# Three chained stages kept with features on partitions, the token scale carried, the squares summed on GpSimd

### Which function is being tuned?

```python
def cond(x, W, A, Bm, scalings, adapter_idx):            # x: (4, 512, 512)
    delta = (x @ A[adapter_idx].T) @ Bm[adapter_idx].T * scalings[adapter_idx]
    return x @ W.T + delta

def ffn(x, ...):
    amp = sigmoid(x @ amp_w + amp_b)
    ph = tanh(x @ ph_w + ph_b) * pi
    h = (cos(ph) + sin(ph)) * amp
    for l in range(2):
        e = h @ ent_w[l] + ent_b[l]
        h = layer_norm(h + e @ ent_pw[l] + ent_pb[l], ln3_g[l], ln3_b[l])
        t = einsum('bsd,pdf->pbsf', h, path_w[l]) + path_b[l][:, None, None, :]
        mod = cos(phase[l]) + sin(phase[l])
        h = layer_norm(h + (t * mod[:, None, None, :]).sum(0), ln4_g[l], ln4_b[l])
    return h

out = x + ffn(cond(x, ...), ...)
```

### Which lines change?

Stages 0 to 2 now have features on partitions: the stage's matrix is the stationary operand and the whole batch of 512 tokens moves, so the result is in the form that the next stage reads, and the transposes are gone. The per-token factor lies along the free axis there. It isn't applied in stages 0 to 2: the activations stay unscaled, the bias is multiplied by a carried scale `tau` (one row of 512 tokens, spread over the partitions), and the recursion `sum_sq = sum_sq * EPS + squares` keeps the norm. ScalarE squares each tile into SBUF, VectorE adds one of the squares and GpSimd the others, a plain fp32 matmul with ones sums over partitions, and ScalarE's Sqrt with three VectorE operations makes `tau`. For stage 3, whose tokens are on partitions, 4 pairs of one-column matmuls give the sum. The next batch's slices are spread over three places (`FILL`), after stages 0, 1 and 2. In batch 0 the two last tiles of the stage 2 matrix are finished between the output tiles of stage 0. GpSimd's share of the bias sums in the first part goes to VectorE. In the last batch, which has no slices to put between stages, the first two tiles of a stage are taken in two parts with the norm's matmul between them. The input of batches 2 and 3 is loaded to another buffer.

```diff
@@ -188,8 +192,6 @@
         lo_done = sem("lo_done")
         step_done = sem("step_done")
...
                                             None, ALU.mult).then_inc(path_b_set, 1)
 
-            part, total = path_t[:, 0, :], path_t[:, 1, :]
-            own.inc(nc.gpsimd.memset(total, 0.0), pool)
...
-            for n, k in enumerate(POOL_ACC):
-                pool.wait_ge(raw_in[k % RING], raw_value(k))
-                own.inc(nc.gpsimd.tensor_scalar(part, raw_slot[k % RING][:, D:2 * D], col[:, ENT_B + k:ENT_B + k + 1],
-                                                None, ALU.mult), pool)
-                nc.gpsimd.tensor_tensor(total, total, part, ALU.add).then_inc(pool_acc, 1)
-                pool.wait_ge(pool_acc, n + 1)
-            pool.wait_ge(acc_done, acc_value(FT))
-            nc.gpsimd.tensor_tensor(bias[:, 0, :], bias[:, 0, :], total, ALU.add).then_inc(pool_joined, 1)
...
+            def scale_chain(n, tiles, done):
                 c, one = slice(n, n + tiles), slice(0, tiles)
...
                 own.inc(nc.gpsimd.tensor_tensor(corr[:, c], var[:, c], newton_a[:, one], ALU.mult))
...
+                nc.gpsimd.tensor_tensor(rstd[:, c], root[:, c], var[:, c], ALU.mult).then_inc(done, 1)
+
+            def carried_scale(b):
+
+                pool.wait_ge(rho_in, b + 1)
+                scale_chain(2 * NT, NT, rho_done)
+
+            def token_scale(b, i):
+                n = 3 * NT + i
+                c = slice(n, n + 2)
+                pool.wait_ge(sq_done, b * NT + i + 2)
+                own.inc(nc.gpsimd.tensor_tensor(var[:, c], sumsq[:, c], eps_sum[:, 0:2], ALU.add), pool)
+                scale_chain(n, 2, r_done)
...
+            def square_add(b, st, m):
+
+                n = st * KT + m
+                pool.wait_ge(squared, b * 12 + n + 1)
+                pool.wait_ge(added, sums(b, st, m) - 1)
+                nc.gpsimd.tensor_tensor(sum_sq, sum_sq, squares[n % 2], ALU.add).then_inc(added, 1)
+
             def batch(b, with_next):
...
+                square_add(b, 0, 2)
+                square_add(b, 0, 3)
+                pool.wait_ge(res_in, b * 16 + 16)
+                for i in range(NT):
+                    nc.gpsimd.tensor_tensor(res[:, i, :], res[:, i, :], gb[:, 1, :],
+                                            ALU.add).then_inc(res_done, 1)
+                for st in (1, 2):
+                    for m in range(1, KT):
+                        square_add(b, st, m)
+                carried_scale(b)
+                token_scale(b, 0)
                 if with_next:
+                    token_scale(b, 2)
...
+                act.wait_ge(stage_done, (n + 1) * KT)
+                act.wait_ge(acc_done, acc_value(L * FT if st == 2 else FT))
+                nc.scalar.activation(bias[:, st, :], bias[:, st, :], ACT.Copy,
                                      accum_out=rowsum[:, 16 + st:17 + st]).then_inc(bias_sum, 1)
...
             stage_high(2, 0)
             stage_high(2, 1)
-            stage_tile(2, 2)
-            stage_tile(2, 3)
...
-            def z_high(b, st, i):
-                t = st * NT + i
-                act.wait_ge(t_mm, b * 12 + t + 1)
-                nc.scalar.activation(z_h[:, :, i * P:(i + 1) * P],
-                                     bank[TURN_BANK + t % 2][:, :].rearrange("p (k t) -> p k t", k=KT),
-                                     ACT.Copy).then_inc(zhi, 1)
...
+            def z_high(b, st, m):
+                act.wait_ge(v_done, b * 16 + st * KT + m + 1 + NT)
+                nc.scalar.activation(feature_h[st + 1][:, m, :], work[:, m, :], ACT.Copy).then_inc(zhi, 1)
+
+            def square(b, st, m):
+
+                n = st * KT + m
+                if n >= 2:
+                    act.wait_ge(added, sums(b, (n - 2) // KT, (n - 2) % KT))
+                elif b:
+                    act.wait_ge(added, sums(b - 1, 2, 2 + n))
+                nc.scalar.activation(squares[n % 2], work[:, m, :], ACT.Square).then_inc(squared, 1)
+
+            def feature_tile(b, st, m):
+                z_high(b, st, m)
+                square(b, st, m)
+
+            def norm_root(b, st):
+
+                act.wait_ge(norm_mm, b * 3 + st + 1)
+                nc.scalar.activation(tau, bank[NORM_BANK][:, :], ACT.Sqrt).then_inc(tau_root, 1)
+
+            def token_square(b, i):
+                n = 3 * NT + i
+                act.wait_ge(added, sums(b, 2, KT - 1))
...
+            def batch(b, with_next):
+                if b == 0:
+                    bias_rows(2)
+                    act.wait_ge(llo, KT)
+                if with_next:
+                    for k in range(KT):
+                        x_high(b + 1, k)
+                for m in range(KT):
+                    feature_tile(b, 0, m)
+                    if b == 0 and m in (1, 2):
+                        stage_tile(2, m + 1)
+                if b == 0:
+                    bias_rows(3)
+                if with_next:
+                    p_high(b + 1, bank[P_BANK])
...
+                    for s in FILL[0]:
+                        next_gate(b, s)
+                norm_root(b, 0)
+                for m in range(KT):
+                    feature_tile(b, 1, m)
+                if with_next:
+                    for s in FILL[1]:
+                        next_gate(b, s)
+                norm_root(b, 1)
+                for m in range(KT):
+                    feature_tile(b, 2, m)
+                    if with_next and m < 2:
+                        turn_sin(b + 1, 2 * m, turn)
...
-                if l == 0 and k in POOL_ACC:
-                    return
...
+            def feature_out(b, st, m):
+
+                n = st * KT + m
                 dve.wait_ge(y_mm, b * 16 + n + 1)
+                column = bias_col[:, st, m:m + 1]
                 if st == 0:
-                    dve.wait_ge(out_done, b * NT + i + 1)
-                    nc.vector.tensor_tensor(work[:, i, :], bank[Y_BANK + i][:, :], bias[:, st, :],
+                    dve.wait_ge(out_done, b * NT + m + 1)
+                    if b == 0 and m >= 2:
+                        dve.wait_ge(stage_done, 3 * KT + m + 1)
+                    nc.vector.tensor_scalar(work[:, m, :], bank[Y_BANK + m][:, :], column, None,
                                             ALU.add).then_inc(v_done, 1)
                 else:
-                    dve.wait_ge(r_done, b * 8 + (n - NT) // 2 + 1)
-                    nc.vector.scalar_tensor_tensor(work[:, i, :], bank[Y_BANK + i][:, :], rstd[:, n - NT:n - NT + 1],
-                                                   bias[:, st, :], ALU.mult, ALU.add).then_inc(v_done, 1)
-
...
+                    dve.wait_ge(squared, b * 12 + n - KT + 1)
+                    dve.wait_ge(zlo, b * 12 + n - KT + 1)
+                    dve.wait_ge(tau_done, b * 2 + st)
+                    nc.vector.scalar_tensor_tensor(work[:, m, :], tau, column, bank[Y_BANK + m][:, :],
+                                                   ALU.mult, ALU.add).then_inc(v_done, 1)
+
+            def square_add(b, st, m):
+
+                n = st * KT + m
+                dve.wait_ge(squared, b * 12 + n + 1)
+                if st == 0 and m == 1:
+                    dve.wait_ge(norm_mm, b * 3)
+                    last = nc.vector.scalar_tensor_tensor(sum_sq, squares[0], KT * EPS, squares[1], ALU.add, ALU.add)
+                elif m == 0:
+                    dve.wait_ge(norm_mm, b * 3 + st)
+                    last = nc.vector.scalar_tensor_tensor(sum_sq, sum_sq, EPS, squares[n % 2], ALU.mult, ALU.add)
+                last.then_inc(added, 1)
+
+            def z_low(b, st, m):
+                dve.wait_ge(zhi, b * 12 + st * KT + m + 1)
+                nc.vector.tensor_tensor(feature_l[st + 1][:, m, :], work[:, m, :],
+                                        feature_h[st + 1][:, m, :].bitcast(F32), ALU.subtract).then_inc(zlo, 1)
+
+            def feature_tile(b, st, m):
+                feature_out(b, st, m)
+                if m == (2 if st == 0 else 1):
+                    square_add(b, st, m - 1)
+                z_low(b, st, m)
+
+            def norm_tau(b, st):
+
+                dve.wait_ge(tau_root, b * 2 + st + 1)
+                own.inc(nc.vector.reciprocal(tau_q, tau), dve)
+                own.inc(nc.vector.tensor_tensor(tau_q, bank[NORM_BANK][:, :], tau_q, ALU.mult), dve)
+                nc.vector.tensor_tensor(tau, tau, tau_q, ALU.add).then_inc(tau_done, 1)
+
+            def carried_sum(b):
+
+                dve.wait_ge(norm_mm, b * 3 + 3)
+                nc.vector.tensor_copy(var[:, 2 * NT:3 * NT], bank[NORM_BANK][:, 0:NT]).then_inc(rho_in, 1)
+
+            def token_out(b, i):
+                n = 3 * NT + i
+                dve.wait_ge(y_mm, b * 16 + n + 1)
+                dve.wait_ge(rho_done, b + 1)
+                dve.wait_ge(squared, b * 12 + 2 * KT + i + 1)
+                dve.wait_ge(zlo, b * 12 + 2 * KT + i + 1)
```

(208 more changed lines are left out.)

203 lines of the change are left out of this document (77 added, 126 removed).

### What did one profiled run look like?

How to read it: one execution, slowest core, us unless ns; L and a number is a source line. 1 busy time by engine, 2 the same in 40 slices (tenths; PEclk the granted TensorE clock), 3 DMA queues, 4 the chain that set the end, 5 groups by cost and what they waited for, 6 DMA issues and landing times.

```text
span 441.4 us, 5574 instructions
## 1 busy us (share of the span) xinstructions
PE 430.8 (98%) x1990; PEld 351.5 (80%) x1990; DVE 243.5 (55%) x329; ACT 229.4 (52%) x432; POOL 145.7 (33%) x294
## 2 busy tenths in 40 slices
PE   8999999999999999999999999999999999999993
PEld 7888887888887886788887778888778888878882
DVE  4776798685396766541246643124674404464456
ACT  5726543785974775343932633583253458233351
POOL 3291294120130007411017553001864300287321
PEclk9999999999999999999999999999999999999998
DMA  8673647484173400000004300000520000022002
GB/s 272 246 285 110 227 165 235 148 284 145 50 244 117 185 1 1 1 0 0 1 24 157 131 0 1 0 1 25 189 98 0 2 0 1 0 95 97 0 1 95
DMA packets 12846, 40.12 MB, mean 91 GB/s; under 512 B 2322, under 2 KB 2322, under 8 KB 11796
## 3 DMA queue, kind: packets, MB, share of 16 engines
q1 hardware_dynamic: 12532, 37.68, 24.9%
q10 hardware_dynamic: 288, 2.10, 1.3%
HBM read 34.53 MB, written 5.24 MB: 90 GB/s over the span
## 4 chain that ended last, share of the span: by engine, by line
PE 86%; DVE 6%; ACT 3%; issue 3%; POOL 2%; DVEq 0%; ACTq 0%; POOLq 0%
PE bank L1025 31%; PE bank L1038 25%; PE bank L1108 20%; PE bank L1173 4%; DVE work L944 2%; PE bank L1112 2%; PE bank L1076 2%; ACT bank L698 2%; DVE work L926 1%; PE bank L1047 1%; DVE work L930 1%; PE bank L1088 1%; DVE raw L974 1%; PE bank L1134 1%; ACT x_h L575 1%
## 5 line engine op out<-in xcount | busy, mean ns | idle before, releaser
L1025 PE MATMUL bank<-stage_h,z_h 128*128 128x512 f32 x192 | 78.1, 407 | 0.2
L1025 PE MATMUL bank<-stage_h,z_l 128*128 128x512 f32 x192 | 75.5, 393 | 0.0
L1025 PE MATMUL bank<-stage_l,z_h 128*128 128x512 f32 x192 | 75.1, 391 | 0.0
L698 ACT ACTIVATE bank<-work 128x512 f32<-128x512 f32 x64 | 38.4, 600 | 59.6 <-DVE work L930 31.6
L930 DVE SCALAR_TENSOR_TENSOR work<-bank,rstd,bias 128x512 f32<-128x512 f32 x48 | 36.0, 750 | 59.2 <-PE bank L1025 59.1
L457 POOL TENSOR_TENSOR var<-sumsq,eps_sum 128x2 f32<-128x2 f32 x31 | 7.1, 229 | 184.7 <-ACT bank L698 184.7
L689 ACT ACTIVATE z_h<-bank 128x512 fp32r<-128x512 f32 x48 | 28.6, 596 | 74.5 <-PE bank L1173 74.2
L1108 PE MATMUL bank<-x_h,mb_h 128*128 128x512 f32 x128 | 50.6, 396 | 0.0
L1108 PE MATMUL bank<-x_h,mb_l 128*128 128x512 f32 x128 | 50.0, 390 | 0.0
L1108 PE MATMUL bank<-x_l,mb_h 128*128 128x512 f32 x128 | 49.9, 390 | 0.0
L936 DVE TENSOR_TENSOR z_l<-bank,z_h 128x512 fp32r<-128x512 f32 x48 | 33.1, 689 | 27.1 <-ACT z_h L689 27.1
(11 more groups left out here) (167 smaller groups left out, 917.4 us busy)
## 6 DMA issues: line engine op xcount, KB each, us to landing
raw<-in_ent SPq DMA_DIRECT2D x24, 512.0 KB, 4.3
work<-in_ent SPq DMA_DIRECT2D x8, 512.0 KB, 4.7
raw<-in_xr SPq DMA_DIRECT2D x4, 1024.0 KB, 4.8
out<-raw SPq DMA_DIRECT2D x16, 256.0 KB, 2.5
raw<-in_path SPq DMA_DIRECT2D x6, 512.0 KB, 4.2
fold<-in_ap SPq DMA_DIRECT2D x8, 256.0 KB, 6.0
amp<-in_xt SPq DMA_DIRECT2D x2, 1024.0 KB, 5.1
amp<-in_xt ACTq DMA_DIRECT2D x2, 1024.0 KB, 4.8
```

Source lines behind the costliest of these rows:

```text
L698: nc.scalar.activation(bank[SQUARE_BANK][:, :], work[:, i, :], ACT.Square, accum_out=sumsq[:, n:n + 1]).then_inc(sq_done, 1)
L1025: last = nc.tensor.matmul(dst, a, b, start=n == 0, stop=n == len(passes) - 1)
```

### How long did it take before?

| | |
|---|---|
| time, median of 3 runs | 443.11 us (442.35 to 443.35) |
| profiled execution: time, span | 443.31 us, 441.4 us |
| TensorE (matmul) busy | 430.8 us, 98% |
| VectorE busy | 243.5 us, 55% |
| ScalarE busy | 229.4 us, 52% |
| GpSimd busy | 145.7 us, 33% |
| granted TensorE clock, mean | 0.995 of full speed |

### Faster or slower?

The kernel now needs 7.2% more time.

The changed kernel takes 474.93 us (median, 473.42 to 476.50) against 442.90 us: the ratio is 1.0724, with an interval of 1.0679 to 1.0769. It is 32 us slower, and outside the range that was forecast.

What follows compares the result with a forecast made beforehand. TensorE, busy 98% of the span, was taken to bound the kernel: 443.1 - 8.8 + 7 + 3 + 3 = 447.3 us, lowered to 446.0 because waits may overlap, with a range of 440.0 to 450.5.

Steps and rivals of the forecast that it cites:

- Work removed: On TensorE: 21.1 us of transposes off, 8.8 us of fp32 matmuls and 3.5 us of one-column passes added, net 8.8 us less.
- The batches with slices: In the batches the chain of waits was to stay on TensorE's matmuls; the sum had no separate wait for their slices.
- The last batch: No slices to hide behind: split outputs of third and fourth tiles come 1.5 to 2 us late at two stage changes, 3 us.
- Batch 0: TensorE, done with four products at 165.4, waits until about 173 for the last tile of the stage 2 matrix, some 7 us.
- The end: Stage 3's outputs bunch on VectorE, and the last one begins about 3 us later behind the last product.

### Why was the prediction wrong?

The forecast was 446.0 us, slower, within 440.0 to 450.5; it came out at 474.9. The direction was right and the size was not. The main cause of the outcome is work of VectorE and ScalarE in series that TensorE's own work doesn't cover: from each of the first two norms of a batch to the next tiles (Sqrt with its table load, a full-width reciprocal, two more VectorE operations), and in each of stages 0 to 2 four tiles that the two engines take in turn, 2.05 us each. With the reciprocal replaced by a multiplication the kernel took 459.3 us. With VectorE's order changed, so that it takes a tile's output ahead of the low half of the tile before, it took 463.5, and with Sqrt replaced by Copy 470.2. With these three edits and the last two tiles of the stage 2 matrix finished earlier it took 451.2, which is 23.7 of the 32.0 us.

**Work removed: right.** The forecast took 21.1 us of transposes off and put 12.3 us of norms on, 8.8 us less. The norms took 0.87 us (eight) and 0.79 us (four), 10.1 us in all, so 11.0 us less. The eight had been priced at 1.10 us by a pair of passes that began behind a wait; other pairs of that kind in the trace before took 0.86. The kernel with all four edits shows a part of the saving: 74.6 us for a batch with slices against 75.7 before.

**The batches with slices: no term, and the first step that failed.** The sum had no cost for the batches that make the next one's slices, apart from the stage 2 matrix in batch 0; the slices after a stage were taken to hide whatever stands between the stages. Measured from stage 3 of one batch to stage 3 of the next, the two stretches took 79.3 and 80.9 us against 75.7, so with 2.7 us less work on TensorE, 6.3 and 7.8 us of waits and slow clock. TensorE was idle for 5.6 us in each, on the way into slices and inside them. The longest wait, 3.5 us, has no norm ahead of it: it is for the low half of the next batch's adapter product, which VectorE takes behind the four output tiles of stage 0. The other two, 1.6 and 0.5 us, are for banks that ScalarE's gates empty, and the gates stand in ScalarE's program behind the tiles that wait for `tau`, the carried scale. With the multiplication for the reciprocal these two were gone and the first stayed. With a tile's output taken ahead of the low half of the last, no operation less, the first fell to 1.5 us and the others to 0.6, and both stretches came back to 75.5 us.

**The last batch: the mechanism was right, the size was not.** The forecast gave 3 us to tiles that come late at two changes of stage, behind a norm, Sqrt and three VectorE operations. TensorE waited at all three changes, 7.9 us in all, 1.9 of them at the first, which has no norm ahead of it. From stage 3 of batch 2 to the end the kernel took 13.5 us more; with 2.7 us less work and an end that is 2.4 us later, waits and slow clock are 13.8 us. What was mis-sized is "three VectorE operations": the forecast gave them no duration, and 3 us for everything leaves room for ordinary ones alone, which take about 0.7 us each; the reciprocal took 3.35 us, against 0.49 for a multiplication of the same tile. The trace before had a reciprocal of one column, 0.15 us like its neighbours, which says nothing of the cost by element. With the multiplication in its place this stretch fell from 81.8 to 74.4 us. Two reciprocals stand in it, 5.7 us of the 7.4, and the clock stayed full where it had been at half for 6.8 us. The Trainium skill, in "VectorE: DVE Perf Modes", section "First, the fixed hardware budget", says that the reciprocal is an iterative divide with a repeat count of 8; the trace agrees that it isn't an ordinary operation, 3.35 us against 0.69 for the addition behind it.

**Sqrt's table.** It had no term either. In the batches Sqrt stands between Tanh and Sigmoid, and each change costs 1.28 us of ScalarE: 12 loads more than with Copy, 15.4 us. The run with Copy in its place gave back 4.8 us. The Trainium skill, in "ScalarE: Activation LUTs", section "What ACT_TABLE_LOAD costs", gives 1283 ns for the load, as measured here, and 1380 ns more for a drain. No such drain shows here: a gate's last operation ended at 205.07, the load ran from 205.10 to 206.38 and Sigmoid began at 206.39. The measurement decides, 1.28 us a change.

**Batch 0: seen, but hardly a cost of its own.** The forecast put about 7 us on TensorE's wait for the stage 2 matrix, and the wait was 7.64 us, ending at 172.8 (forecast: 173; it took the fold to end at 154.3, where the row before ends at 154.4). But little of it could be had back alone: with the matrix finished early the kernel took 474.3 us, and stage 3 of batch 0 began 1.9 us sooner. TensorE then waited 4.3 us for the low half of the adapter product, a little further on, as VectorE was behind by the same x_l and output tiles. A wait that is seen at the first semaphore can hide the next one on the same late engine. The gates added 2.3 us of waits in this batch, and the clock was at half for 6.8 us from 169.9 us on, neither of which had a term.

**The end: right.** The last output of stage 3 was to begin 3 us later behind the last product. It began 0.89 us behind it before (433.88 to 434.77) and 3.26 now (461.96 to 465.22), 2.4 us more.

**The clock: no term.** Behind stretches of waits TensorE's granted clock fell from full speed (2.4 GHz) to half (1.2 GHz). In the changed kernel's last batch, twelve matmuls after the third wait of a stage took 4.61 us; at full clock twelve took 2.77 in a row, and 2.83 to 3.04 behind a wait. Two stretches there (length, then busy us of TensorE, its weight loads, VectorE, ScalarE and GpSimd, then the granted clock):

```profile
428.00:432.00 4.00, 1.89 (x6) 0.97 (x6) 3.21 (x6) 2.30 (x4) 1.28 (x1) 1.00 0.00 0
433.00:436.00 3.00, 3.00 (x9) 2.33 (x8) 0.69 (x1) 1.00 (x2) 1.59 (x2) 0.50 0.00 0
```

In the first stretch TensorE (the second number) was busy for 1.89 of 4 us, at full clock; in the second it was busy throughout, at 0.50. Up to its last product the changed kernel had the clock at half for 6.8 us in batch 0 and three times for 3.4 us, once on the way to stage 3 of batch 2 and twice in the last batch; the kernel before had it at full speed all that time from the first batch on. TensorE was busy for 14.1 of these 17.0 us, so by an estimate from these figures the clock cost at most 7.0 us of the 30.5 by which the spans differ.

**GpSimd's additions: not the cause here.** With all 32 of them done by VectorE, 21.9 us of work for it, the kernel took 476.0 us, no gain, and 32 of VectorE's low halves took 775 ns each against 776. But with VectorE one tile ahead the additions run beside its low halves, and half of those took 1.1 to 1.8 us instead of 0.69. No run moved the additions away in that order.

**What stays open.** With all four edits 8.7 us of the median remain (6.9 in the profiled execution), and the trace puts 6.3 us in the stretch to the end and 2.9 in batch 0, less 2.2 in batches 1 and 2. In the last batch, what is left of the chain (14.6 and 13.65 us between norms against some 12 of TensorE work) and the later end fit it. How much of that is GpSimd beside VectorE's low halves, of which 32 took 1032 ns on average against 776, no run tells, and none took the norms out of that batch alone. The single gains aren't clean terms either: the clock fell at other places in each run, and they add up to more than the four edits gave together.

### What carries over to other kernels?

When a change trades an operation of the busiest engine for a dependent chain on others, add up the chain from the releasing instruction to the released one, at its own durations and in the program order of each engine, and hold it against the work that is to hide it. That work must itself be free of the chain: here the filling slices waited for a small product that stood behind four tiles in VectorE's program, and for banks that were emptied behind the chain. Order counts as speed does: one tile of lag between two engines that take turns gave back 11.5 us for no operation less. After such a change look at the durations again, as other operations now run side by side.

### What did the runs show of the hardware that was not expected?

- VectorE's RECIPROCAL on 128x512 fp32 took 3.35 us, and a multiplication by a constant on the same tile 0.49. On 128x1 both kinds took 0.15.
- The clock fell behind short waits, none over 1.1 us: in the last batch TensorE was busy 1.89 of 4.00 us and then worked at 0.50 of its clock for some 3.4 us, and twelve matmuls took 4.61 us instead of 2.77 to 3.04. With VectorE one tile ahead the waits in the last batch grew to 2.0 us at the longest and its two slow stretches to 6.8 us each, and the stretch to the end took 83.5 us against 81.8.
- VectorE's subtraction of two 128x512 tiles in SBUF took 0.69 us with GpSimd still, and up to 1.78 us while GpSimd added tiles of that size (1.28 us). The output tiles, whose product is read from PSUM, took 0.73 to 0.75 us either way.
